# Query, key and position banks emptied in another word order, and an earlier first product of the attention scores

## The chip, the cores and the metric

The kernel runs on one core of one Trainium2 chip. The metric is the device time of one execution in microseconds, as the median of several runs. All data is float32.

## The reference

A small vision tower, one block deep, over 64 images of 3 x 96 x 96: a shifted-patch tokenizer (36 tokens of 192 features an image), one attention layer with relative positions, and a routed attention and feed-forward layer, with layer norms between.

```python
h = _L0_tok_ref(x, ...)                        # patches of 5 shifted copies, norm, product to 192
# attention: 12 heads of 16, S = 36 tokens
q = shape_heads(x @ Wq + bq); k = shape_heads(x @ Wk + bk); v = shape_heads(x @ Wv + bv)
pos_k = (rel_table @ Wpk + bpk)[ids]; pos_q = (rel_table @ Wpq + bpq)[ids]
scores = einsum('bhid,bhjd->bhij', q, k)
scores = scores + einsum('bhid,ijhd->bhij', q, pos_k)
scores = scores + einsum('ijhd,bhjd->bhij', pos_q, k)
attn = softmax(scores / sqrt(D * 3.0))
out = einsum('bhij,bhjd->bhid', attn, v) @ Wo + bo
h = _layernorm(h + out)
h = _layernorm(h + _L0_ffn_ref(h, ...))        # routed attention and feed-forward
```

The change touches the attention layer alone: the evictions of q and k, the copies of the position term of the keys, and the first product of the scores.

## The kernel before

Every engine has its own order of work, written out by hand, and semaphores join them. TensorE's matmuls write to `bank`, eight PSUM banks of 512 words on 128 partitions. The stages that matter here follow each other as below.

**Queries and keys (`qk_group` on TensorE).** There are 24 units: for each of six groups of three token tiles (i), two halves of the queries (unit 4i with m = 0, 4i + 1 with m = 1) and two of the keys (4i + 2, 4i + 3). A unit fills a pair of banks, 192 words of each; units 0 and 1 go first, then groups of three units share the six banks 0 to 5, and unit 23 comes alone. In a group the first halves of the products (L651) of all three units come ahead of the second halves (L657). The first half of unit u waits until unit u - 3 has been evicted from the same pair. Who evicts: ScalarE (L1576) takes units 4i and 4i + 2 in four evictions each and unit 4i + 3 in two, so 60 in all; VectorE (L1199, `q_high`) takes unit 4i + 1 in two. Each moves 64 partitions x 192 words out of a pair of banks, adds a bias column, and writes to `qd` (queries) or `kd` (keys), where the 36 tokens of an image lie next to each other and images 72 words apart for one parity r. A bank holds the words in the order token j, image b, parity r. The helpers `images` (destination) and `unit_out` (source) give the order in which both are walked: token side s (the bank of the pair), token j, and image b innermost, so that each next word is 72 words on in the destination and 2 on in the bank. In this stage VectorE (L1203), GpSimd (L1789) and later ScalarE (L1628) also make masked copies of the keys, once the keys are evicted.

**Position term of the keys (p2c).** 18 units of 432 words (L703, L728) go through banks 0 to 5. ScalarE copies the even units to `cA` and `cB` (L1618, L1622) and VectorE the odd ones (L1228, L1232). ScalarE walks head, token i, token j innermost: runs of three or six neighbours in the destination, words 144 apart in the bank (72 in the units of `cB`). VectorE walks j, head, i innermost: neighbours in the bank, words 144 apart in the destination. The copies stand between masked copies on VectorE. TensorE goes on to the first two tiles of values (`values(0)`, L690 and L694) when units 16 and 17 have been copied.

**Position term of the queries (c2p)** adds 18 further units to `cA` and `cB` (L1247, VectorE), and each sixth is written to `c_scratch` in device memory by SP and ScalarE's queue.

**Values.** 18 tiles in groups of 2, 4, 4, 4 and 4 (`VG`), with banks from `vbank`: the first group in banks 6 and 7, the others in turn in 6, 7, 0, 1 and in 2 to 5. The last group uses banks 2 to 5, the one before it 6, 7, 0 and 1. VectorE evicts each with a bias (L1221), ScalarE's queue writes them to `v_scratch`, and SP brings them back, re-ordered, as blocks (L491), each after a load of `c_scratch` (L481).

**Scores.** After all 18 evictions of values (`vz_ready`) a pipeline over 32 pairs of images begins: `scores(n)` (L756) into bank 0 or 1, for n under 3 filler products into bank 2 (`keep_clock`, L548), sum with `c_scratch` and row maximum on VectorE (L1276, L1279), subtraction on GpSimd (L1815), exponential on ScalarE (L1661), transposition (L765), copy (L1644), product with the values (`blend`, L776).

Of the kernel before, what the change touches and what calls it, by code (L numbers as in the profile page):

```python
# [13 lines left out]
GRID = 6  # L14
T = GRID * GRID
# [9 lines left out]
NT = B * T // P  # L25
TPR = NT // GRID
# [14 lines left out]
GC = 4 * T  # L41
# [12 lines left out]
def build(nc, x, wtok, gb, watt, wattp, wval, wout, colq, relt, wffn, w1, g2b2, w2, brow, col, bf1, br, cst, lower, out):  # L54
    with ExitStack() as ctx:
# [3 lines left out]
        def sem(name):  # L59
            return ctx.enter_context(nc.semaphore(name))  # L60
# [74 lines left out]
        cA = ax[:, 0:T * GC].rearrange("p (i c) -> p i c", i=T)  # L135
        cB = ax[:, T * GC:T * GC + T // 2 * GC].rearrange("p (i c) -> p i c", i=T // 2)
# [101 lines left out]
        bank = ctx.enter_context(nc.psum_tensor("bank", [P, 8, 512], F32))  # L238
# [50 lines left out]
        vz_ready = sem("vz_ready")  # L289
# [3 lines left out]
        p2c_dve = sem("p2c_dve")  # L293
# [93 lines left out]
        HC = CHUNK // 2  # L387
        QE_DVE = [(0, k) for k in range(6)]
        QE_ACT = [(1, k) for k in range(6)]
        VG = (0, 2, 6, 10, 14, 18)  # L390
# [4 lines left out]

        def images(blocks, r, i):

            return blocks[64 * r:64 * r + 64, r::2, GRID * i:GRID * i + GRID].rearrange("p b (s j) -> p s j b", s=2)

        def unit_out(u, h, r):  # L400

            return bank[64 * h:64 * h + 64, 2 * (u % 3):2 * (u % 3) + 2, 0:HC].rearrange("p s (j b r) -> p s j b r", j=TPR, r=2)[:, :, :, :, r]

        def keys_of(g, r, c):

# [137 lines left out]
        def _(pe):  # L543

            def keep_clock(products, b):

                for _ in range(products):
                    pe.matmul(bank[:, b, 0:P], ident, ident, start=True, stop=True)  # L548
# [161 lines left out]
            for u in range(T // 2):  # L710
                s, x = u // 3, u % 3
# [21 lines left out]
            for u in range(T // 2):  # L733
                s, x = u // 3, u % 3
# [17 lines left out]
            def scores(n):  # L752
                if n >= 2:
                    pe.wait_ge(s_sum, n - 1)
                for g in range(GQ):
                    mm = pe.matmul(bank[0:2 * T, n % 2, g * GC:(g + 1) * GC].rearrange("p (e j) -> p e j", e=4),  # L756
                                   qd[:, g, 2 * n:2 * n + 2, :].rearrange("p b t -> p (b t)"), ke[:, g, :, n, :], start=True, stop=True)
                mm.then_inc(s_ps, 1)

            def turn(n):  # L760
                if n >= 2:
                    pe.wait_ge(pt_sb, n - 1)
                pe.wait_ge(s_exp, n + 1)
                for k in range(4):
                    mm = pe.transpose(bank[0:H3 * T, 2 + n % 2, k * 2 * T:(k + 1) * 2 * T],  # L765
                                      sring[0:2 * T, n % NR, k * H3 * T:(k + 1) * H3 * T], ident[0:2 * T, 0:2 * T])
                mm.then_inc(pt_ps, 1)

            def blend(n):
                pe.wait_ge(pt_sb, n + 1)  # L770
                pe.wait_ge(v_in[n // 2 % 2], 48 * (n // 4 + 1))
                if n >= 2:
                    pe.wait_ge(s_nrm, n - 1)
                for k in range(4):
                    for ib in range(2):
                        mm = pe.matmul(bank[64 * ib:64 * ib + T, 6 + n % 2, k * VC:(k + 1) * VC],  # L776
                                       ptr[0:H3 * T, n % 2, k, T * ib:T * ib + T],
                                       vbd[0:H3 * T, n // 2 % 2, 2 * (n % 2) + ib, k, :], start=True, stop=True)
                mm.then_inc(o_ps, 1)

            def o_turn(n):
                pe.wait_ge(s_nrm, n + 1)
                if n >= 2:
                    pe.wait_ge(o_sb, n - 1)
                for m in range(2):
                    mm = pe.transpose(bank[0:HALF, 4 + n % 2, m * P:m * P + 100], osb[0:100, n % 2, m * HALF:(m + 1) * HALF],  # L786
                                      ident[0:100, 0:100])
                mm.then_inc(ot_ps, 1)

            pe.wait_ge(vz_ready, NT)  # L790
            pe.wait_ge(k_ready, 12 * GQ)
            pe.wait_ge(km_ready, 4 * GQ)
            for n in range(PAIRS + 5):
                if n < PAIRS:
                    scores(n)
                if n < 3:
                    keep_clock((2, 8, 8)[n], 2)
                if n == 4:
                    pe.wait_ge(sbank_zero, 1)
                if 0 <= n - 4 < PAIRS:  # L800
                    blend(n - 4)
                if n >= 5:
                    o_turn(n - 5)
                if 0 <= n - 3 < PAIRS:
                    turn(n - 3)
# [44 lines left out]
            for i in range(GRID):  # L850
                for m in range(2):
                    u = 2 * i + m
# [182 lines left out]
        def _(dve):  # L1035
# [159 lines left out]
            def q_high(i):  # L1195
                u = 4 * i + 1
                dve.wait_ge(qk_ps, u + 1)
                for r in range(2):
                    dve.tensor_scalar(images(qd[:, 2, :, :], r, i), unit_out(u, r, r), colqs[64 * r:64 * r + 64, 1:2], None,  # L1199
                                      ALU.add).then_inc(q1_ready, 1)  # L1200

            def masked(g, e, r, c):
                dve.tensor_scalar(ke[64 * r:64 * r + 64, g, e, :, 18 * c:18 * c + 18], keys_of(g, r, c),  # L1203
                                  hm4[64 * r:64 * r + 64, e:e + 1], None, ALU.mult).then_inc(k_ready, 1)
# [18 lines left out]
            for u in range(1, T // 2, 2):  # L1223
                s, x = u // 3, u % 3
                dve.wait_ge(p2c_ps, u + 1)
                if x < 2:
                    j0 = GRID * s + 3 * x
                    dve.tensor_copy(cA.rearrange("p i (h j) -> p j h i", h=4)[:, j0:j0 + 3, :, :],  # L1228
                                    bank[:, u % 6, 0:3 * GC].rearrange("p (j h i) -> p j h i", j=3, i=T)).then_inc(p2c_dve, 1)
                else:  # L1230
                    j0 = GRID * s
                    dve.tensor_copy(cB.rearrange("p i (h j) -> p j h i", h=4)[:, j0:j0 + GRID, :, :],  # L1232
                                    bank[:, u % 6, 0:3 * GC].rearrange("p (j h i) -> p j h i", j=GRID, h=4)).then_inc(p2c_dve, 1)
                if u == 1:
                    dve.wait_ge(kt_ready, 6 * GRID)
                for a in late[u // 2 + min(u // 2, 3):u // 2 + 1 + min(u // 2 + 1, 3)]:
                    masked(*a)
# [4 lines left out]
            for u in range(T // 2):  # L1242
                s, x = u // 3, u % 3
# [304 lines left out]
        def _(act):  # L1548
# [19 lines left out]
            def qk_out(u):  # L1568
                i, which, m = u // 4, u % 4 // 2, u % 2
                if not which and m:  # L1570
                    return
                act.wait_ge(qk_ps, u + 1)
                for g, h in ((0, 0), (1, 1)) if m == 0 else ((2, None),):
                    for r in range(2):
                        s0 = 64 * (r if h is None else h)
                        act.activation(images(kd[g] if which else qd[:, g, :, :], r, i), unit_out(u, s0 // 64, r), ACT.Identity,  # L1576
                                       bias=colqs[s0:s0 + 64, 2 * which + m:2 * which + m + 1]
                                       ).then_inc(kt_ready if which else q_ready, 1)
# [391 lines left out]
```

## Time and profile before

| | before |
|---|---|
| median of 3 runs | 506.2 us (505.58 to 507.23) |
| profiled execution | 504.28 us, its span 502.4 us |
| mean granted TensorE clock in it | 0.94 |
| TensorE matmul busy | 444.3 us (88%) |
| VectorE busy | 323.9 us (64%) |
| ScalarE busy | 191.4 us (38%) |
| GpSimd busy | 163.1 us (32%) |
| chain that ended last | TensorE 67%, VectorE 12%, ScalarE 10%, DMA 6% |

The profiled execution is one run; its own time is the span and 1.9 us around it. Busy times of the engines overlap, so they don't add up to the span. The chain is followed back from the last instruction, at each step to what released it.

### The profile page before, as it was taken

To read this page: it belongs to the slowest core of one execution; us is meant where nothing else is said; L and a number is where in the kernel's file an instruction comes from. 1 tells how busy PE (TensorE), PEld (TensorE's weight loads), DVE (VectorE), ACT (ScalarE), POOL (GpSimd) and SP (SyncE) were. 2 spreads that over 40 slices of the span, in tenths; PEclk is the share of its full clock that TensorE was granted. 3 is DMA by queue.
4 is the path that set the end of the run, shared out by engine and by line. 5 is a ranking of instruction groups with operands and counts; after the bars stand their busy time and mean duration, and the time that the engine had idled before them with its cause. 6 is when DMAs were issued, how large, how long until landed. Compare 5 with 4: busy or idle time off the path is not lost.

```text
span 502.4 us, 9534 instructions
## 1 busy us (share of the span) xinstructions
PE 444.3 (88%) x3774; PEld 393.1 (78%) x3774; DVE 323.9 (64%) x798; ACT 191.4 (38%) x372; POOL 163.1 (32%) x181
## 2 busy tenths in 40 slices
PE   3979999999776689999999878999799998999991
PEld 1759999999655479978888767866688987999990
DVE  3996696673314279756988837637179968576542
ACT  2712312201466784002766612448155243333310
POOL 0023303220723435903555404203032037243710
PEclk9999998999888799999999958999589999999996
DMA  8970300000040000696555560348000040000002
GB/s 333 427 307 1 90 1 1 1 18 0 0 142 0 0 3 1 159 263 152 97 106 93 84 212 26 119 144 151 8 1 2 1 137 3 0 19 29 20 31 47
DMA packets 58566, 40.56 MB, mean 81 GB/s; under 512 B 30586, under 2 KB 56058, under 8 KB 58010
## 3 DMA queue, kind: packets, MB, share of 16 engines
q1 hardware_dynamic: 52714, 33.79, 24.4%
q10 hardware_dynamic: 5552, 5.67, 3.4%
q8 instruction: 30, 0.49, 0.4%
q0 software_dynamic: 256, 0.49, 0.4%
q14 instruction: 14, 0.11, 0.1%
HBM read 26.87 MB, written 13.07 MB: 79 GB/s over the span
## 4 chain that ended last, share of the span: by engine, by line
PE 67%; DVE 12%; ACT 10%; DMA 6%; issue 3%; POOL 1%; SPq 1%; POOLq 0%; DVEq 0%; ACTq 0%
PE bank L562 16%; PE bank L1013 7%; PE bank L997 5%; ACT arena_x L1576 4%; PE bank L703 4%; PE bank L651 3%; PE bank L1002 3%; PE bank L756 3%; PE bank L814 3%; PE bank L776 2%; DMA arena_nn<-c_scratch 2%; PE bank L871 2%; PE bank L728 2%; PE bank L786 2%; PE bank L920 2%
## 5 line engine op out<-in xcount | busy, mean ns | idle before, releaser
L562 PE MATMUL bank<-arena_qk,arena_x 128*128 128x193 f32 x528 | 92.4, 334 | 4.0 <-DVE arena_x L1079 3.6
L562 PEld LDWEIGHTS bank<-arena_qk,arena_x 128*128 128x128 f32 x528 | 89.2, 195 | 5.9 <-issue 5.9
L1815 POOL TENSOR_TENSOR arena_nn<-arena_nn,st 72x432 f32<-72x432 f32 x32 | 29.1, 909 | 44.4 <-DVE st L1279 44.4
L651 PE MATMUL bank<-arena_ht,arena_x 128*128 128x192 f32 x96 | 25.8, 418 | 15.8 <-ACT arena_x L1576 7.4
L1013 PE MATMUL bank<-arena_qk,arena_x 128*128 128x192 f32 x216 | 38.6, 330 | 0.0
L1661 ACT ACTIVATE arena_nn<-arena_nn 72x432 f32<-72x432 f32 x32 | 18.0, 564 | 50.9 <-POOL arena_nn L1815 50.9
L1013 PEld LDWEIGHTS bank<-arena_qk,arena_x 128*128 128x128 f32 x216 | 34.9, 189 | 2.2 <-issue 2.2
L651 PEld LDWEIGHTS bank<-arena_ht,arena_x 128*128 128x128 f32 x96 | 20.4, 244 | 20.8 <-issue 20.7
L1740 ACT ACTIVATE arena_x<-bank,bf1s 128x384 f32<-128x384 f32 x36 | 18.3, 578 | 37.6 <-PE bank L1002 37.6
L1760 POOL TENSOR_TENSOR arena_qk<-arena_nn 128x512 f32<-128x512 f32 x6 | 8.0, 1334 | 69.0 <-DVE arena_nn L1087 69.0
L1199 DVE TENSOR_SCALAR arena_x<-bank,colqs 64x192 f32<-64x192 f32 x12 | 6.7, 561 | 35.7 <-PE bank L657 35.5
L756 PE MATMUL bank<-arena_qk,arena_x 128*72 128x144 f32 x192 | 28.9, 286 | 0.9 <-DVE arena_x L1221 0.9
L1576 ACT ACTIVATE arena_x<-bank,colqs 64x192 f32<-64x192 f32 x36 | 21.6, 601 | 16.8 <-PE bank L657 16.1
L997 PE MATMUL bank<-arena_ht,arena_qk 128*128 128x192 f32 x144 | 25.6, 328 | 1.5 <-ACT arena_ht L1733 1.3
L997 PEld LDWEIGHTS bank<-arena_ht,arena_qk 128*128 128x128 f32 x144 | 23.5, 190 | 2.3 <-ACT arena_ht L1733 1.9
L1820 POOL TENSOR_TENSOR lnb<-lnb,nhalf 128x3 f32<-128x3 f32 x11 | 9.5, 860 | 44.7 <-DVE lnb L1472 32.0
L1276 DVE TENSOR_TENSOR arena_nn<-bank,arena_nn 72x432 f32<-72x432 f32 x32 | 19.2, 600 | 6.8 <-DMA arena_nn<-c_scratch 4.1
L1837 POOL TENSOR_TENSOR arena_x<-arena_x,bias 128x192 f32<-128x192 f32 x18 | 13.3, 762 | 31.6 <-ACT arena_x L1703 25.4
L756 PEld LDWEIGHTS bank<-arena_qk,arena_x 128*72 128x72 f32 x192 | 22.5, 143 | 1.2 <-DVE arena_x L1221 1.2
L1558 ACT ACTIVATE arena_ring<-arena_x 128x1536 f32<-128x1536 f32 x12 | 17.5, 1481 | 13.3 <-DVE arena_nn L1087 12.2
L776 PEld LDWEIGHTS bank<-arena_ring 108*36 108x36 f32 x512 | 14.3, 116 | 9.4 <-ACT arena_ring L1644 9.0
L776 PE MATMUL bank<-arena_ring 108*36 108x51 f32 x512 | 18.8, 217 | 3.0 <-ACT arena_ring L1644 2.6
(230 smaller groups left out, 1013.7 us busy)
## 6 DMA issues: line engine op xcount, KB each, us to landing
arena_x<-in_x SPq DMA_DIRECT2D x3, 1536.0 KB, 19.6
arena_nn<-c_scratch SPq DMA_DIRECT2D x16, 243.0 KB
c_scratch<-arena_x SPq DMA_DIRECT2D x12, 216.0 KB, 4.3
arena_x<-in_x ACTq DMA_DIRECT2D x3, 768.0 KB, 7.5
arena_ht<-in_wtok SPq DMA_DIRECT2D x4, 576.0 KB, 11.2
arena_x<-in_x SPq DMA_DIRECT2D x1, 2304.0 KB, 29.1
chosen_scratch<-swb SPq DMA_DIRECT2D x2, 864.0 KB, 4.8
v_scratch<-arena_x ACTq DMA_DIRECT2D x6, 288.0 KB, 3.8
```

The lines of the kernel that those rows point to most:

```text
L562: mm = pe.matmul(bank[:, b, c0:c0 + D + 1], xs[:, slot(r), c, u, :], vw[:, a, u, c, :], start=(first and c == 0), stop=(last and c == CH - 1))
L651: pe.matmul(bank[:, 2 * (u % 3) + h, 0:HC], wqk[:, which, h, m * P:(m + 1) * P], ht[:, h, t0:t0 + HC], start=True, stop=False)
L703: mm = pe.matmul(bank[64 * g:64 * g + 64, b, c0:c0 + GC].rearrange("p (h w) -> p h w", w=T), src[g][:, :, t], bdt[:, side, g, :, T - 1 - t ...
L756: mm = pe.matmul(bank[0:2 * T, n % 2, g * GC:(g + 1) * GC].rearrange("p (e j) -> p e j", e=4), qd[:, g, 2 * n:2 * n + 2, :].rearrange("p b ...
L776: mm = pe.matmul(bank[64 * ib:64 * ib + T, 6 + n % 2, k * VC:(k + 1) * VC], ptr[0:H3 * T, n % 2, k, T * ib:T * ib + T], vbd[0:H3 * T, n // ...
L997: pe.matmul(bank[:, 2 * (k % 3) + h, 0:HC], w1s[:, h, k * P:(k + 1) * P], (n2a, n2b)[h][:, i * CHUNK:(i + 1) * CHUNK].rearrange("p (j h b) ...
L1013: mm = pe.matmul(bank[:, 6 + n % 2, 0:D], hid[:, i % 3, k, j * P:(j + 1) * P], w2s[:, k, :], start=(k == 0), stop=(k == FF // P - 1))
L1276: dve.tensor_tensor(sring[0:2 * T, n % NR, :], bank[0:2 * T, n % 2, 0:HT_COLS], cring[0:2 * T, n // 2 % 2, n % 2, :], ALU.add).then_inc(s_ ...
L1576: act.activation(images(kd[g] if which else qd[:, g, :, :], r, i), unit_out(u, s0 // 64, r), ACT.Identity, bias=colqs[s0:s0 + 64, 2 * whic ...
L1661: act.activation(sring[0:2 * T, n % NR, :], sring[0:2 * T, n % NR, :], ACT.Exp, scale=float((3 * DH) ** -0.5)).then_inc(s_exp, 1)
L1740: act.activation(hid[:, i % 3, k, :].rearrange("p (j h b) -> p h j b", h=2, b=B), bank[:, 2 * (k % 3):2 * (k % 3) + 2, 0:HC].rearrange("p ...
L1815: pool.tensor_tensor(sv, sv, mx[0:2 * T, n % NR, :].unsqueeze(2).to_broadcast([2 * T, H, T]), ALU.subtract).then_inc(s_sub, 1)
```

## The change

It changes the order in which the words of three kinds of evictions are walked. Every word still goes to the same place. For queries and keys (both engines) the token pair (s, j) becomes innermost, which is six neighbouring words in the destination, and in the bank a step of 64 words, or to the second bank of the pair, at each word. For VectorE's position copies j becomes innermost, as ScalarE has it already. On TensorE the wait for all 18 evictions of values ahead of `scores(0)` becomes one for the first 14, and the full wait comes behind `scores(0)`.

```diff
         def images(blocks, r, i):
 
-            return blocks[64 * r:64 * r + 64, r::2, GRID * i:GRID * i + GRID].rearrange("p b (s j) -> p s j b", s=2)
+            return blocks[64 * r:64 * r + 64, r::2, GRID * i:GRID * i + GRID].rearrange("p b (s j) -> p b s j", s=2)
 
         def unit_out(u, h, r):
 
-            return bank[64 * h:64 * h + 64, 2 * (u % 3):2 * (u % 3) + 2, 0:HC].rearrange("p s (j b r) -> p s j b r", j=TPR, r=2)[:, :, :, :, r]
+            return bank[64 * h:64 * h + 64, 2 * (u % 3):2 * (u % 3) + 2, 0:HC].rearrange("p s (j b r) -> p r b s j", j=TPR, r=2)[:, r, :, :, :]
@@ TensorE
-            pe.wait_ge(vz_ready, NT)
+            pe.wait_ge(vz_ready, VG[-2])
             pe.wait_ge(k_ready, 12 * GQ)
             pe.wait_ge(km_ready, 4 * GQ)
             for n in range(PAIRS + 5):
                 if n < PAIRS:
                     scores(n)
+                if n == 0:
+                    pe.wait_ge(vz_ready, NT)
                 if n < 3:
                     keep_clock((2, 8, 8)[n], 2)
@@ VectorE
                 if x < 2:
                     j0 = GRID * s + 3 * x
-                    dve.tensor_copy(cA.rearrange("p i (h j) -> p j h i", h=4)[:, j0:j0 + 3, :, :],
-                                    bank[:, u % 6, 0:3 * GC].rearrange("p (j h i) -> p j h i", j=3, i=T)).then_inc(p2c_dve, 1)
+                    dve.tensor_copy(cA.rearrange("p i (h j) -> p h i j", h=4)[:, :, :, j0:j0 + 3],
+                                    bank[:, u % 6, 0:3 * GC].rearrange("p (j h i) -> p h i j", j=3, i=T)).then_inc(p2c_dve, 1)
                 else:
                     j0 = GRID * s
-                    dve.tensor_copy(cB.rearrange("p i (h j) -> p j h i", h=4)[:, j0:j0 + GRID, :, :],
-                                    bank[:, u % 6, 0:3 * GC].rearrange("p (j h i) -> p j h i", j=GRID, h=4)).then_inc(p2c_dve, 1)
+                    dve.tensor_copy(cB.rearrange("p i (h j) -> p h i j", h=4)[:, :, :, j0:j0 + GRID],
+                                    bank[:, u % 6, 0:3 * GC].rearrange("p (j h i) -> p h i j", j=GRID, h=4)).then_inc(p2c_dve, 1)
```

## Rows read from the trace of the kernel before

**Rows 1.** The chain of waits, 120 to 260 us: start, duration, what.

```profile
by line: ACT arena_x L1576 13.8%; PE bank L703 13.2%; PE bank L651 11.1%; PE bank L756 6.5%; PE bank L728 6.0%; PE bank L690 4.9%; PE bank L657 4.5%; ACT arena_ring L1576 4.3%; PE bank L776 4.3%; PE bank L562 4.2%; ACT arena_nn L1576 3.4%; 
...
226.18 4.27 DMA v_scratch<-arena_x
...
231.94 3.78 DMA arena_nn<-c_scratch
```

**Rows 2.** Busy time of each engine, granted clock and DMA by stretch.

```profile
core 0: us, PE busy (x) PEld busy (x) DVE busy (x) ACT busy (x) POOL busy (x), PEclk, DMA share, GB/s
127.00:182.00 55.00, 37.22 (x199) 29.16 (x197) 18.69 (x39) 35.16 (x61) 23.99 (x16) 0.84 0.10 33
...
139.00:143.00 4.00, 2.91 (x9) 2.34 (x9) 0.00 (x0) 3.69 (x7) 2.71 (x2) 0.57 0.07 22
152.00:156.00 4.00, 3.28 (x10) 3.15 (x11) 0.00 (x0) 2.99 (x5) 0.00 (x0) 0.60 0.00 0
166.00:174.00 8.00, 6.76 (x27) 5.01 (x27) 1.80 (x4) 4.45 (x8) 3.46 (x2) 0.57 0.00 0
182.00:200.00 18.00, 17.92 (x290) 17.69 (x288) 17.29 (x24) 11.76 (x19) 11.23 (x6) 1.00 0.01 2
```

**Rows 3.** ScalarE's instructions in order of time: first and last of one round.

```profile
136.60 1.23 ACT L1576 ACTIVATE arena_x<-bank,colqs 64x192 f32<-64x192 f32 x2 [3.80 <-PE bank L657]
...
140.36 2.48 ACT L1576 ACTIVATE arena_x<-bank,colqs 64x192 f32<-64x192 f32 x4
```

**Rows 4.** Groups of ScalarE's instructions: busy us, mean ns of one.

```profile
L1576 ACT ACTIVATE arena_x<-bank,colqs 64x192 f32<-64x192 f32 x36 | 21.6, 601 | 16.8 <-PE bank L657 16.1
...
L1649 ACT COPY arena_ht<-bank 96x144 f32<-96x144 f32 x32 | 12.8, 399 | 1.6 <-PE bank L786 1.6
...
L1692 ACT ACTIVATE arena_qk<-bank,colb 96x384 f32<-96x384 f32 x12 | 6.9, 577 | 5.4 <-PE bank L858 5.4
...
L1688 ACT COPY arena_x<-bank 128x193 f32<-128x193 f32 x18 | 5.2, 317 | 5.0 <-PE bank L834 5.0
L1726 ACT COPY arena_x<-bank 72x512 f32<-72x512 f32 x8 | 4.6, 582 | 8.4 <-PE bank L935 8.4
...
L1618 ACT COPY arena_x<-bank 128x432 f32<-128x432 f32 x6 | 3.2, 528 | 2.7 <-PE bank L703 2.6
```

**Rows 5.** Groups of VectorE's instructions: busy us, mean ns of one.

```profile
L1279 DVE TENSOR_REDUCE st<-arena_nn 72x12 f32<-72x432 f32 x32 | 19.2, 599 | 1.1
...
L1247 DVE TENSOR_TENSOR arena_x<-bank,arena_x 128x432 f32<-128x432 f32 x18 | 10.9, 608 | 2.6 <-PE bank L703 0.4
...
L1440 DVE TENSOR_REDUCE arena_ring<-arena_qk 96x40 f32<-96x240 f32 x16 | 8.5, 573 | 0.3
...
L1199 DVE TENSOR_SCALAR arena_x<-bank,colqs 64x192 f32<-64x192 f32 x12 | 6.7, 561 | 35.7 <-PE bank L657 35.5
...
L1228 DVE COPY arena_x<-bank 128x432 f32<-128x432 f32 x6 | 5.5, 916 | 0.1
...
L1221 DVE TENSOR_TENSOR arena_x<-bank,bias 128x192 f32<-128x192 f32 x18 | 5.2, 351 | 6.0 <-PE bank L694 6.0
...
L1418 DVE TENSOR_TENSOR arena_ring<-bank,mx 128x432 f32<-128x432 f32 x2 | 2.6, 1284 | 0.1
```

**Rows 6.** TensorE's instructions in order of time; in brackets the idle time before.

```profile
142.99 0.89 PE L651 MATMUL bank<-arena_ht,arena_x 128*128 128x192 f32 x4 [0.87 <-ACT arena_x L1576]
143.81 1.25 PE L657 MATMUL bank<-arena_ht,arena_x 64*128 64x192 f32 x12
...
152.72 3.88 PE L651 MATMUL bank<-arena_ht,arena_x 128*128 128x192 f32 x12 [2.01 <-ACT arena_x L1576]
...
161.04 1.54 PE L651 MATMUL bank<-arena_ht,arena_x 128*128 128x192 f32 x8 [1.61 <-ACT arena_x L1576]
...
169.52 1.62 PE L651 MATMUL bank<-arena_ht,arena_x 128*128 128x192 f32 x4 [0.88 <-ACT arena_x L1576]
171.07 2.29 PE L657 MATMUL bank<-arena_ht,arena_x 64*128 64x192 f32 x12
...
200.90 0.92 PE L690 MATMUL bank<-arena_ring,arena_ht 128*128 128x192 f32 x4 [0.98 <-DVE arena_x L1232]
...
226.20 0.96 PE L756 MATMUL bank<-arena_qk,arena_x 128*72 128x144 f32 x6 [0.91 <-DVE arena_x L1221]
```

**Rows 7.** First sum on VectorE and first product with values on TensorE.

```profile
227.38 0.60 DVE L1276 TENSOR_TENSOR arena_nn<-bank,arena_nn 72x432 f32<-72x432 f32 x1 [0.68 <-DMA arena_nn<-c_scratch]
...
234.54 0.56 PE L776 MATMUL bank<-arena_ring 108*36 108x51 f32 x16 [0.17 <-DMA arena_ring<-v_scratch]
```

## The prediction

> **What bounds the kernel now.** I read the page first: TensorE is busy 88% of the span and leads the chain, so an eviction can pay only where TensorE waits for it. The chain of waits for 120 to 260 us [rows 1] shows where that is. Three entries of one line, the evictions at L1576, hold 13.8, 4.3 and 3.4% of these 140 us, 21.5% or 30.1 us. At 0.602 us each that is 50 of the 60 evictions of L1576. In the query and key stage (about 127 to 182 us) the reader is to see a ping-pong: TensorE is busy 37.2 and ScalarE 35.2 of 55 us [rows 2], because three pairs of banks are filled as a group, and the next group's first product into a pair waits until ScalarE has emptied it. From 182 to 200 us TensorE is busy 17.92 of 18 us [rows 2]: there it bounds alone, and the evictions lie beside it.
>
> The chain's evictions come in rounds of 4, 10, 6, 4, 6, 10, 6 and 4, read off ScalarE's order of work; one round of ten lasts from 136.60 to 142.84 us, so one step is 0.624 us: 0.602 and 0.022 of handover [rows 3].
>
> **Query and key banks, ScalarE.** The old walk writes words 72 apart and reads words 2 apart. The new one writes runs of six neighbours and reads with a hop at every word (64 apart, or into the next bank). No row has exactly that, so I price both sides. For a write without hops [rows 4]: the copies of 193 and 512 contiguous words, 317 and 582 ns, give 0.831 ns a word. L1692, the same operation with a bias column on 384 contiguous words, takes 577, so 192 words take 577 - 192 x 0.831 = 417 ns. The old 601 then holds 184 ns of stride, 0.96 a word. L1649, which reads neighbours and writes words 64 apart, has (399 - 276) / 144 = 0.85 a word (276 is 317 - 49 x 0.831), so the write side explains nearly all of it. For the read side there is L1618, the ScalarE form of the position copies: it already writes runs (of three) and reads words 144 apart, and takes 528 ns, where 432 contiguous words would take 317 + 239 x 0.831 = 516. The hop in the bank costs 12 ns in all. I take 417 ns; the bound from above is the read hop at VectorE's price in SBUF: L1440 takes 573 ns for 240 words read with a stride, L1279 599 for 432 in order; at one cycle a word (from these and L1247, about 1.04 ns) 240 would take 399, so 0.73 a word [rows 5], and 417 + 192 x 0.73 = 557 ns.
>
> Does another path come in when these steps shrink? TensorE's own share in each round is what stands between the last bank freed and ScalarE's next start: a first half of 0.89 us and the first unit of the second halves [rows 6]. At 0.44 a step a round of ten still has its fourth, sixth and tenth eviction 0.9 and 1.8 us apart, against 0.65 us for one unit's first half at the full clock (1.54 for two less 0.89 for one), so ScalarE stays last. The same holds for the rounds of six. VectorE's two evictions in a group (561 ns each) are done before the ScalarE eviction that the next product but one waits for. So the term is 50 x 0.184 = **-9.2 us**, with TensorE's parts as they are.
>
> **The clock.** In the profiled execution TensorE got about half speed in four of the groups: the granted clock was 0.57 from 139 to 143 us, 0.60 from 152 to 156, and 0.57 from 166 to 174 [rows 2], that is mostly the 1.2 GHz level; before most of these it had waited some 2 us for ScalarE. Two of them cost. The group at 152.72 took 3.88 us for three first halves [rows 6], against some 2.2. With new evictions, at half speed, its second halves begin 4 x 0.44 + 0.14 + 3.8 = 5.7 us after the round's first eviction; at full speed the round's other evictions end it, 8 x 0.44 + 0.14 + 0.8 = 4.5. The last group of the round of ten (169.52) has 1.62 in place of 0.89 and second halves of 2.29 in place of 1.25, of which a third stands before ScalarE's next start: 1.1 us. Together 2.3 us can come back, as the waits ahead of them shrink from 2.0 to 1.3 us; nothing proves that they will, and new half-speed groups may come elsewhere. I take **-1.0**, with -2.3 and +1.5 as ends (one more group at half speed costs about what each of these does).
>
> **Query banks, VectorE.** The L1199 evictions take 561 ns [rows 5]. They become 351 at best, the time of L1221 for 192 contiguous words, and may stay at 561 if the read hop takes the write hop's place. They hide behind ScalarE in every group: 0.
>
> **Position copies, VectorE.** Nine copies of 432 words take 916 ns (L1228). L1247, as many words from a bank in order, takes 608, so the stride is 0.71 a word. The new form has L1618's walk, where ScalarE pays almost nothing. VectorE has no row with a hop in a bank; the price lies between 608 and 916 or somewhat over. TensorE waits in this stage once: for the last copy, with 0.98 us idle [rows 6]. That gives 0.27 back at 608, nothing at 916. I take **-0.2**. If the copies grew by 0.2 each, VectorE, which is busy 17.29 of these 18 us [rows 2], would come out up to 9 x 0.2 = 1.8 late; that is the upper end.
>
> On this step the Trainium skill speaks against the change: "Vector Engine (DVE) Microarchitecture Reference", section 5.2, has a hop at every element cost about 0.65 of a cycle on whichever port makes it, read or write, and none between runs of two words or more. The write side and the SBUF read side of this trace agree (0.71 and 0.73 ns a word). By that rule, were it to hold for reads of a bank, this step's sum is 0 in place of -0.2.
>
> **The moved wait.** The first scores may start after 14 evictions of values, while the last four (TensorE now idles 0.91 us [rows 6]) are in work. Behind the full wait now stand the filler products and the second scores, which are released when they are today. But the first sum on VectorE waits 0.68 us longer than the scores, for the transfer of position scores; the first product with values, at 234.54, waits for v_scratch's way back [rows 7]; and the chain goes through v_scratch (4.27 us) and the next load of c_scratch (3.78) [rows 1]. These transfers start from the last value eviction and from the queue, which don't move. The cover is theirs; without it 0.8 us would be gained. I take **0**, between -0.2 (the 0.17 us that TensorE arrives late) and 0. No DMA is added, and no queue gets another order.
>
> **Sum.** -9.2 - 1.0 - 0.2 = -10.4 us. What follows the stage shifts as a whole: the masked keys on GpSimd and VectorE wait for the same evictions. The profiled execution took 504.28 us, its span 502.4 and 1.9 around it; it would take 493.9. The median of the runs shown is 506.2, 1.9 above it, so the median would be **495.8**.
>
> **Rivals.**
> The read hop costs what the write hop did. L1440 speaks for it, L1618 against it. Evictions take 557 ns, 50 x 0.044 = 2.2 us gained: 504.0. The same page and section of the Trainium skill would say this. Chance 0.06.
> Runs of six are priced halfway, 0.50 us an eviction: 50 x 0.1 = 5 gained, 501.2. L1618 with shorter runs speaks against it. Chance 0.05.
> TensorE becomes the bound: it gets half speed in more groups, because it has no fewer waits, only shorter ones. Three groups at 1.1 to 1.5 us each take back 4: 500. The half-speed rows speak for it, its higher busy share against. Chance 0.07.
> On the other side: a read that hops, partly into the second bank, costs more than the old stride. The dearest read of a bank in this trace is L1418, 1284 ns for 432 words against 608 in order, 1.56 a word [rows 5]. At 417 + 192 x 1.56 = 717 ns, 50 x 0.116 is 5.8 more: 512.0. It decides from 601 ns on; from 631 it can be measured. L1618 speaks against it. Chance 0.03.
> The walk changes nothing that the engine feels: 506.2. Chance 0.02.
>
> **Numbers.** The forecast has 0.77. Its own ends are -12.0 (-9.2, -2.3, -0.3, -0.2) and, with 0.45 an eviction (-7.6), +1.5 and 0, -6.1. The rivals near it reach to 501. Leaving out 2 in 10 I take 493.2 to 499.8. A change under 0.3%, 1.5 us, can't be told from none. Faster: 0.94; the same: 0.03; slower: 0.03.
>
> **What would show it.** L1576 near 420 ns (557 or more: the read hop); the last product of L657 near 171 us, not 182; L1228 between 610 and 920 and TensorE idle 0.7 or 1.0 us ahead of L690; the granted clock from 127 to 171 us above 0.84; from the last value eviction on, all distances as before. The forecast is wrong if the L1576 rows stay long, or if they shorten and TensorE at half speed fills the time.

## The result and the profile after

| | before | after |
|---|---|---|
| median | 506.12 us (505.58 to 507.23, 4 runs) | 492.04 us (490.92 to 493.49, 4 runs) |
| profiled execution | 504.28 us, span 502.4 | 490.92 us, span 489.1 |
| mean granted TensorE clock | 0.94 | 0.97 |
| ScalarE busy | 191.4 us | 183.3 us |

The ratio is 0.972, 95% interval 0.969 to 0.975. The change makes the kernel 14.1 us faster, where 10.4 was forecast with 493.2 as the lower end: the sign and the way the time is saved came as predicted, the size lies outside the range. Some executions of one and the same kernel are longer, at a lower granted clock; the ratios leave these out, so that a ratio and the medians can differ, and three of the profiles used below (moved wait alone, position copies alone, short fillers) are of such executions.

The first reading is the price of one eviction, from the groups of ScalarE's and VectorE's instructions (busy us, mean ns), against [rows 4] and [rows 5]:

```profile
L1578 ACT ACTIVATE arena_x<-bank,colqs 64x192 f32<-64x192 f32 x36 | 15.3, 424 | 13.6 <-PE bank L657 12.9
...
L1620 ACT COPY arena_x<-bank 128x432 f32<-128x432 f32 x6 | 3.2, 527 | 3.1 <-PE bank L703 3.1
```

```profile
L1201 DVE TENSOR_SCALAR arena_x<-bank,colqs 64x192 f32<-64x192 f32 x12 | 5.0, 416 | 24.6 <-PE bank L657 24.4
L1230 DVE COPY arena_x<-bank 128x432 f32<-128x432 f32 x6 | 4.2, 692 | 1.4 <-PE bank L703 1.3
L1234 DVE COPY arena_x<-bank 128x432 f32<-128x432 f32 x3 | 1.8, 607 | 1.1 <-PE bank L728 0.9
```

ScalarE's evictions fell from 601 to 424 ns, VectorE's from 561 to 416, VectorE's copies from 916 to 692 (runs of three) and from 910 to 607 (L1232, L1234, runs of six). The last is the time of 432 words read in order (L1247, 608): reading a bank with a hop at every word cost VectorE nothing that can be seen.

The second reading is TensorE's order of time in the query and key stage, against [rows 6]; idle time before in brackets:

```profile
129.83 2.12 PE L651 MATMUL bank<-arena_ht,arena_x 128*128 128x192 f32 x12
...
145.12 1.54 PE L651 MATMUL bank<-arena_ht,arena_x 128*128 128x192 f32 x8 [1.32 <-ACT arena_x L1578]
...
147.73 1.25 PE L657 MATMUL bank<-arena_ht,arena_x 64*128 64x192 f32 x12
...
157.92 0.89 PE L651 MATMUL bank<-arena_ht,arena_x 128*128 128x192 f32 x4 [0.92 <-ACT arena_x L1578]
...
185.82 0.92 PE L690 MATMUL bank<-arena_ring,arena_ht 128*128 128x192 f32 x4 [0.71 <-DVE arena_x L1234]
```

The group that took 3.88 us after a wait of 2.01 now finds a wait of 1.32 and runs at full speed, and so does the one at 157.92 (0.89 where it was 1.62). The row to notice is the first: the kernel before had this group at half speed too (granted clock 0.57 from 132 to 136 us), and the prediction does not name it. The group itself waits for nothing; the transposition just ahead of it had waited 1.60 us for a copy that ScalarE makes behind its first four evictions, and 0.89 us after the change:

```profile
131.98 0.30 PE L620 MATMUL bank<-cs,nat 128*128 128x128 f32 x1 [1.60 <-ACT arena_ht L1609]
...
132.23 3.80 PE L651 MATMUL bank<-arena_ht,arena_x 128*128 128x192 f32 x12
```

By stretches, against [rows 2], the granted clock is 1.00 in the whole stage:

```profile
127.00:167.00 40.00, 28.51 (x189) 21.55 (x186) 14.90 (x31) 25.11 (x60) 23.46 (x16) 1.00 0.13 45
167.00:185.00 18.00, 18.00 (x292) 17.73 (x290) 15.19 (x24) 10.86 (x19) 12.14 (x6) 1.00 0.01 3
```

The third reading is the start of the scores, against [rows 7]:

```profile
210.14 0.96 PE L756 MATMUL bank<-arena_qk,arena_x 128*72 128x144 f32 x6
...
219.80 0.56 PE L776 MATMUL bank<-arena_ring 108*36 108x51 f32 x16 [1.21 <-DMA arena_ring<-v_scratch]
```

```profile
213.00 0.60 DVE L1278 TENSOR_TENSOR arena_nn<-bank,arena_nn 72x432 f32<-72x432 f32 x1 [1.38 <-DMA arena_nn<-c_scratch]
```

The first scores no longer wait for a value eviction. What TensorE gains there it waits ahead of the first product with values (1.21 us in place of 0.17), and VectorE's first sum waits 1.38 in place of 0.68: the transfers set the pace, as forecast.

The 13.3 us between the two spans divide as follows. "The stage" is from the start of ScalarE's first eviction of the queries to the first product of the position term; the experiments use it too, since it is free of what happens elsewhere.

| stretch | before | after | difference |
|---|---|---|---|
| start to the first query eviction | 129.0 | 127.3 | -1.7 |
| the stage | 53.1 | 40.0 | -13.2 |
| position term to the first values (L690) | 18.8 | 18.6 | -0.2 |
| first values to the last attention transposition | 93.4 | 94.5 | +1.1 |
| from there to the end | 208.1 | 208.8 | +0.7 |

The first row has nothing to do with the change: the tokenizer's products ran at 0.97 of the clock in one profile and at 1.00 in the other, and other profiles of both walks fall on either side (127.1 to 129.1). So 1.7 us of the difference between these two profiles are luck. The last two rows are transfers and clock, and scatter too. (Differences are taken before rounding.)

### The profile page after: what moved, and what is told of

It is laid out like the page before. It is cut to its first block, busy times and chain, and to the rows that moved or that the text cites. A ratio compares the mean times of both kernels' runs of the same rounds, so it can differ in the third digit from the quotient of the medians.

```text
span 489.1 us, 9534 instructions
## 1 busy us (share of the span) xinstructions
PE 433.0 (89%) x3774; PEld 382.4 (78%) x3774; DVE 319.4 (65%) x798; ACT 183.3 (37%) x372; POOL 167.0 (34%) x181
## 4 chain that ended last, share of the span: by engine, by line
PE 63%; DVE 12%; ACT 8%; DMA 7%; issue 4%; POOL 2%; SPq 1%; POOLq 0%; DVEq 0%; ACTq 0%
PE bank L562 13%; PE bank L1015 7%; PE bank L999 5%; PE bank L703 4%; DMA arena_nn<-c_scratch 3%; ACT arena_x L1578 3%; PE bank L1004 3%; PE bank L816 3%; PE bank L651 2%; PE bank L873 2%; PE bank L756 2%; PE bank L947 2%; PE bank L776 2%; PE bank L728 2%; PE bank L922 2%
## 5 line engine op out<-in xcount | busy, mean ns | idle before, releaser
L562 PE MATMUL bank<-arena_qk,arena_x 128*128 128x193 f32 x528 | 89.4, 327 | 4.7 <-DVE arena_x L1081 4.0
L562 PEld LDWEIGHTS bank<-arena_qk,arena_x 128*128 128x128 f32 x528 | 86.2, 189 | 6.3 <-issue 6.3
L1663 ACT ACTIVATE arena_nn<-arena_nn 72x432 f32<-72x432 f32 x32 | 18.0, 564 | 51.8 <-POOL arena_nn L1817 51.8
L1015 PEld LDWEIGHTS bank<-arena_qk,arena_x 128*128 128x128 f32 x216 | 34.9, 189 | 2.2 <-issue 2.2
L651 PE MATMUL bank<-arena_ht,arena_x 128*128 128x192 f32 x96 | 20.0, 339 | 10.2 <-ACT arena_x L1578 5.4
L651 PEld LDWEIGHTS bank<-arena_ht,arena_x 128*128 128x128 f32 x96 | 15.1, 189 | 14.7 <-issue 14.7
L1839 POOL TENSOR_TENSOR arena_x<-arena_x,bias 128x192 f32<-128x192 f32 x18 | 16.1, 936 | 29.5 <-ACT arena_x L1705 23.2
L1560 ACT ACTIVATE arena_ring<-arena_x 128x1536 f32<-128x1536 f32 x12 | 17.6, 1482 | 13.3 <-DVE arena_nn L1089 12.4
L1201 DVE TENSOR_SCALAR arena_x<-bank,colqs 64x192 f32<-64x192 f32 x12 | 5.0, 416 | 24.6 <-PE bank L657 24.4
L1611 ACT COPY arena_ht<-bank 128x256 f32<-128x256 f32 x18 | 6.6, 373 | 36.9 <-PE bank L621 36.9
```

What stands on the lines that cost most here:

```text
L562: mm = pe.matmul(bank[:, b, c0:c0 + D + 1], xs[:, slot(r), c, u, :], vw[:, a, u, c, :], start=(first and c == 0), stop=(last and c == CH - 1))
L651: pe.matmul(bank[:, 2 * (u % 3) + h, 0:HC], wqk[:, which, h, m * P:(m + 1) * P], ht[:, h, t0:t0 + HC], start=True, stop=False)
L1015: mm = pe.matmul(bank[:, 6 + n % 2, 0:D], hid[:, i % 3, k, j * P:(j + 1) * P], w2s[:, k, :], start=(k == 0), stop=(k == FF // P - 1))
L1560: act.activation(sq[:, o % 2, :, :].rearrange("p c q -> p (c q)"), xs[:, slot(r), :, :, :].rearrange("p c u q -> p (c u q)"), ACT.Square). ...
L1663: act.activation(sring[0:2 * T, n % NR, :], sring[0:2 * T, n % NR, :], ACT.Exp, scale=float((3 * DH) ** -0.5)).then_inc(s_exp, 1)
```

## The experiments

The kernel before ran again beside each of three groups of experiments, with medians of 503.6, 505.0 and 505.2 us (23, 17 and 11 runs; 500.2 to 512.8), so single runs scatter by more than 1%. Ratios are to the before of the same group. For parts of a few microseconds the stage is the finer measure; each stage time is of one profile.

| kernel | median us | ratio, 95% interval | the stage, us | ScalarE / VectorE eviction, ns |
|---|---|---|---|---|
| before | 506.1 | 1 | 53.1 | 601 / 561 |
| q and k walk alone | 493.0 | 0.978 (0.973 to 0.983) | 40.0 | 424 / 416 |
| moved wait alone | 503.7 | 0.995 (0.991 to 0.999) | 53.6 | 601 / 561 |
| position copies alone | 503.6 | 0.996 (0.991 to 1.000) | 54.0 | 601 / 560 |
| old walk, long fillers | 500.5 | 0.984 (0.975 to 0.993) | 51.5 | 602 / 564 |
| old walk, short fillers | 500.4 | 0.987 (0.983 to 0.991) | 51.8 | 602 / 564 |
| old walk, fillers in every wait | 499.3 | 0.990 (0.984 to 0.996) | 49.6 | 604 / 563 |
| changed kernel again | 493.5 | 0.977 (0.973 to 0.982) | 40.0 | 425 / 416 |
| runs of three | 492.9 | 0.977 (0.971 to 0.982) | 41.4 | 450 / 423 |
| near hops | 496.8 | 0.984 (0.978 to 0.990) | 45.7 | 498 / 458 |
| new walk on ScalarE alone | 493.3 | 0.980 (0.974 to 0.986) | 40.0 | 424 / 561 |
| keys to VectorE | 486.3 | 0.966 (0.961 to 0.972) | 37.1 | 424 / 416 |
| keys to VectorE, filler | 484.2 | 0.963 (0.958 to 0.969) | 37.1 | 425 / 416 |

**The parts by themselves.** The first kernel takes only `images` and `unit_out` from the diff.

> The kernel before with the new walk in the query and key evictions alone. Theory A (ScalarE's evictions and TensorE's clock together): nearly the whole change, 13 to 14 us faster than before (about 492.5), evictions of ScalarE near 425 ns, no group of the query and key stage at half speed. Rival B (part of the gain comes from the copies or the moved wait): 2 us or more short of the changed kernel, 494.5 or above.

The second takes only the moved wait, the third only VectorE's copies.

> The kernel before with the moved wait alone. Theory A: within 0.5 us of before (506), the scores of the first pair 0.8 us earlier and the first sum where it was. Rival B: 1 to 3 us faster, because the pipeline of the scores starts earlier.

> The kernel before with VectorE's position copies in the new walk alone. Theory A: 0.2 to 0.3 us faster (505.8), copies at 610 to 700 ns, TensorE's wait ahead of the first values 0.7 in place of 1.0 us. Rival B: 1 us or more faster, because the copies delayed something that the trace of before does not show.

The walk alone gives 0.978 and the whole stage gain; by the medians it is 10.6 us faster where 13 to 14 were expected, and at 493.0 it stays under rival B's 494.5. The other two have medians within 0.2 us of before; their intervals reach to 0.999 and 1.000, so a gain of up to 1% in one of them isn't excluded by the times, but their profiles show none: from the last four evictions of values (L1221) to the first transposition of finished attention (L786) it is 12.5 us with the moved wait against 12.6 before.

The profile of the walk alone held something that I had not foreseen. TensorE at the end of the position term:

```profile
186.86 0.92 PE L690 MATMUL bank<-arena_ring,arena_ht 128*128 128x192 f32 x4 [1.63 <-DVE arena_x L1232]
187.71 0.60 PE L694 MATMUL bank<-arena_ring,arena_ht 64*128 64x192 f32 x4
188.24 2.98 PE L703 MATMUL bank<-bdt,arena_x 128*64 128x144 f32 x24
191.00 1.40 PE L745 MATMUL bank<-bdt,arena_x 128*64 128x144 f32 x12
```

With the stage shorter, VectorE comes out of its masked keys later in relation to TensorE: its first position copy starts 2.67 us after the first product of the position term, where it was 1.93. The old 0.9 us copies don't catch up, and TensorE waits 1.63 us instead of 0.98; then it runs the next products at half speed, 2.98 and 1.40 us, where the changed kernel has

```profile
187.19 1.76 PE L703 MATMUL bank<-bdt,arena_x 128*64 128x144 f32 x24
188.78 0.91 PE L745 MATMUL bank<-bdt,arena_x 128*64 128x144 f32 x12
```

In the stretch the copies are worth 0.9 us of wait and 1.7 of clock behind it (2.98 + 1.40 - 1.76 - 0.91) when the walk is there, and 0.2 to 0.3 when it isn't. A second profile with the walk and the old copies, that of the new walk on ScalarE alone (below), shows the same: 1.60 us of wait, then 3.16 and 1.11. The times of whole kernels can't tell it (0.978 for the walk alone, 0.972 and 0.977 for the whole change).

**How much of the gain is clock.** The old walk with filler products in TensorE's waits: the evictions stay as dear, and only the clock can change.

```diff
+                if jj == 2:
+                    keep_clock(12, 4)
                 h_turn(TPR * (GRID - 1) + jj)
             for u in range(2, 4 * GRID, 3):
+                if u == 5:
+                    pe.wait_ge(ht_ready, NT)
+                keep_clock({5: 14, 8: 4, 11: 14, 14: 4, 17: 14, 23: 14}.get(u, 0), 6)
```

> The kernel before with the old walk everywhere, and filler products in TensorE's waits of the query and key stage (12 ahead of the last transposition, 14 or 4 ahead of each group of three units), which compute nothing that is used. Theory A (half speed in three groups cost some 4 us, and waits bring it): these groups run at full speed, 2 to 4 us faster than before, about 503; ScalarE's evictions stay at 601 ns. Rival C (the half-speed stretches lie beside ScalarE's work and cost nothing, so the gain is all in the evictions): the clock rises in the stage and the time stays within 1 us of before.

The groups ran at full speed, but one filler takes 0.23 us, twice what I had counted, and the first transposition and the last unit came some 2 us late in all (an estimate from TensorE's rows). So the stage says 51.5 with the fillers' own cost in it. The ratio (0.984, at most 0.993) excludes rival C's "within 1 us"; the stage lost only 1.6 us, so most of that gain lies elsewhere in the kernel. Fewer fillers next (6 ahead of the transposition, and 8, 2, 8, 3, 8, 0, 8):

> The old walk everywhere, with fewer filler products than in the run before (6 ahead of the last transposition, 8, 2, 8, 3, 8, 0 and 8 ahead of the groups), so that they fit into TensorE's waits. Theory A: from ScalarE's first eviction to the first product of the position term (53.1 us in the profile before, 51.6 with the longer fillers, of which some 2 us were fillers that came out late) it takes 49.6 us at full speed; so 3.5 us of the change are clock and the other 9.6 are evictions. Rival D (the longer fillers' 1.5 us are all that the clock is worth): 51.5 us again.

The stage took 51.8 us, which looks like rival D. TensorE's rows say otherwise:

```profile
139.46 1.30 PE L651 MATMUL bank<-arena_ht,arena_x 128*128 128x192 f32 x4 [1.62 <-ACT arena_x L1581]
140.69 2.29 PE L657 MATMUL bank<-arena_ht,arena_x 64*128 64x192 f32 x12
...
166.69 1.23 PE L651 MATMUL bank<-arena_ht,arena_x 128*128 128x192 f32 x4 [1.61 <-ACT arena_x L1581]
167.85 2.29 PE L657 MATMUL bank<-arena_ht,arena_x 64*128 64x192 f32 x12
```

Two groups still had a wait of 1.6 us in their middle and fell to half speed there (a third, at 158.20, had a wait of 1.61 and kept full speed). The third kernel puts fillers there too, at the head of the loop over the units of `qk_group`, and keeps the 6 ahead of the last transposition (the `keep_clock` line is wrapped here):

```diff
                 for u in units:
                     i, which, m = u // 4, u % 4 // 2, u % 2
+                    keep_clock({5: 8, 7: 6, 8: 2, 9: 2, 11: 8, 13: 3, 14: 3, 15: 6,
+                                17: 8, 19: 6, 20: 2, 21: 3, 23: 8}.get(u, 0), 6)
```

> The old walk, with filler products also inside the groups of three, ahead of the units that wait for ScalarE. The fillers of the run before left 1.6 us waits inside two groups, and both groups fell to half speed. Theory A: no group at half speed, and from ScalarE's first eviction to the first product of the position term 49.6 us, 3.5 to 4 less than without fillers (53.1 to 54.0 in three profiles of the old walk). Rival D: 51 us or more at full clock.

```profile
130.48 2.12 PE L652 MATMUL bank<-arena_ht,arena_x 128*128 128x192 f32 x12
...
139.56 0.89 PE L652 MATMUL bank<-arena_ht,arena_x 128*128 128x192 f32 x4 [0.28 <-ACT arena_x L1581]
140.38 1.25 PE L658 MATMUL bank<-arena_ht,arena_x 64*128 64x192 f32 x12
```

No wait is over 0.4 us, no group slow, and the stage takes 49.6 us, as theory A has it. Against the 53.1 us of the profile before, the clock is worth 3.5 us of the stage. (The two other profiles of the old walk without fillers, 53.6 and 54.0, would say 4.0 and 4.4; I go by the 3.5.) The whole-kernel ratio, 0.990 (0.984 to 0.996), agrees and is too wide to size it.

**What in the walk costs.** Two further orders of the same six words of an image, in the changed kernel. Runs of three: `p s b j`, the bank of the pair outermost.

> The changed kernel once more, on the chip that the others of this call run on. 12 to 14 us faster than before; ScalarE's first eviction to the first product of the position term 40.0 us; no group of that stage at half speed.

The stage and the clock came as expected; the gain is 11.5 us by the medians (0.973 to 0.982), a little short of 12 to 14.

> The changed kernel with another order in the query and key evictions: in the destination runs of three neighbours (images next, then the bank of the pair), in the bank hops of 64 words without a change of bank between neighbours. Theory A (what costs is a write without a neighbour, not the read hop): evictions within 15 ns of the changed kernel's 425 and 416, time within 1.5 us of it. Rival E (runs must be long, or aligned to a pair of words): 450 to 500 ns, 1 to 4 us slower than the changed kernel.

Near hops: `p b j s`, the bank of the pair innermost, so that writes go 3 on or 2 back.

> The changed kernel with its query and key evictions in a third order: the bank of the pair innermost, so that each write goes 3 words on or 2 back inside the same six words, and each read into the other bank. Theory A (a write needs a neighbour that is adjacent): 560 to 600 ns on ScalarE, 8 to 10 us slower than the changed kernel. Rival G (it is enough that writes stay near each other): within 30 ns of 425, and the changed kernel's time.

| order, innermost last | write steps, words | ScalarE ns | VectorE ns |
|---|---|---|---|
| s j b (before) | 72 | 601 | 561 |
| b j s (near hops) | 3, -2 | 498 | 458 |
| s b j (runs of three) | 1, 1, 70 | 450 | 423 |
| b s j (changed) | 1 in runs of six | 424 | 416 |

Neither theory A nor rival G fits the near hops: they cost 74 and 42 ns above the runs of six, well under half of what steps of 72 cost. How much of this is the write is not shown, for this order also reads from the other bank at every word, where the changed one does so at every third. And runs of three are not free (26 ns on ScalarE), so theory A's 15 ns failed there, and 450 ns is the lower edge of rival E; the time of the kernel is within 1.5 us of the changed one's. The stage follows the prices: 41.4 - 40.0 is 1.4 us, and so is 54 x 0.026 (54 is the number of evictions on the path at full speed, from the ledger below).

For the near hops it follows only in part: 45.7 - 40.0 is 5.7 us, and 54 x 0.074 is 4.0. The rest is mostly clock, for the first group of three ran at half speed again (3.56 us against 2.12):

```profile
129.77 0.45 PE L620 MATMUL bank<-cs,nat 128*128 128x128 f32 x1 [1.20 <-ACT arena_ht L1611]
...
130.22 3.56 PE L651 MATMUL bank<-arena_ht,arena_x 128*128 128x192 f32 x12
```

**VectorE's share.** The old walk on VectorE's query evictions, the new on ScalarE's.

> The kernel before with the new walk in ScalarE's query and key evictions alone; VectorE's keep 561 ns. Theory A (VectorE's are hidden): ScalarE's first eviction to the first product of the position term within 0.4 us of the 40.0 that it takes with both. Rival H: 1 us or more longer, since VectorE's evictions, too, free a pair that TensorE waits for.

The stage takes 40.0 us with evictions of 561 ns on VectorE: they are hidden.

**A version that beats both.** The evictions of units 4i + 3 go to VectorE, with a semaphore of their own, which TensorE and the masked copies of keys now wait for too; some of VectorE's masked copies come ahead of these evictions. The two places at its heart:

```diff
+            def k_high(i):
+                u = 4 * i + 3
+                dve.wait_ge(qk_ps, u + 1)
+                for r in range(2):
+                    dve.tensor_scalar(images(kd[2], r, i), unit_out(u, r, r), colqs[64 * r:64 * r + 64, 3:4], None,
+                                      ALU.add).then_inc(k1_ready, 1)
...
             def qk_out(u):
                 i, which, m = u // 4, u % 4 // 2, u % 2
-                if not which and m:
+                if m:
                     return
```

> The changed kernel with the key units of the second half (two evictions of each six token groups) moved from ScalarE to VectorE. Theory A (ScalarE's evictions still end most of TensorE's waits): rounds of 10 and 6 become 8 and 4, of which some 3 us come back before TensorE's own products bound; 489 on the scale where the changed kernel has 492. Rival F (the stage is bound by TensorE now, or VectorE's masked keys come late and delay the position copies): within 1 us of the changed kernel, or slower.

The stage takes 37.1 us, 2.9 less, as expected. The time fell by more, from a ratio of 0.977 to 0.966, which the stage doesn't account for. A place where the two profiles differ: TensorE's wait for the gathered rows of the routed layer was 1.96 us with full speed behind it here, and in the profile of the changed kernel beside it 2.85 with half speed. Whether the edit or chance made that difference is not shown. These are its rows, and then those of the changed kernel:

```profile
338.02 0.88 PE L897 MATMUL bank<-cs,arena_ring 128*96 128x128 f32 x6 [1.96 <-DMA arena_ring<-normed_scratch,idx]
338.83 3.27 PE L883 MATMUL bank<-arena_ring,arena_nn 128*96 128x64 f32 x36
341.94 2.35 PE L905 MATMUL bank<-arena_x,arena_qk 96*96 96x320 f32 x8
```

```profile
341.43 1.47 PE L893 MATMUL bank<-cs,arena_ring 128*96 128x128 f32 x6 [2.85 <-DMA arena_ring<-normed_scratch,idx]
342.83 6.02 PE L879 MATMUL bank<-arena_ring,arena_nn 128*96 128x64 f32 x36
348.64 4.53 PE L901 MATMUL bank<-arena_x,arena_qk 96*96 96x320 f32 x8
```

The last kernel puts `keep_clock(10, 3)` ahead of that wait, itself behind a wait until bank 3 has been emptied.

> The kernel with the second half of the keys evicted by VectorE, and 10 filler products in TensorE's wait for the gathered rows of the routed layer. In the profiles so far that wait was 2.9 us with half speed behind it (L877 and L899 of the kernel before: 5.95 and 4.33 us), or 2.0 us without (3.2 and 2.2). Theory: the half-speed stretch is gone in every execution, 2 to 5 us off the median of the kernel with the moved key evictions (0.966 of before becomes 0.958 or less) and a narrower spread. Rival: the fillers come out late or the clock falls elsewhere, within 1 us of it.

```profile
337.20 2.45 PE L549 MATMUL bank<-cs 128*128 128x128 f32 x20
339.49 0.84 PE L899 MATMUL bank<-cs,arena_ring 128*96 128x128 f32 x6
340.26 3.27 PE L883 MATMUL bank<-arena_ring,arena_nn 128*96 128x64 f32 x36
```

Its profile has full speed there, and its runs lie between 483.9 and 488.4 us where those without the filler went from 482.4 to 489.7. The medians differ by 2.1 us and the intervals overlap, so that the filler makes it faster is likely and not shown. The expected ratio of 0.958 was not reached (0.963), and two of the six runs were at 488.3 and 488.4, so that the half speed is gone in every execution isn't shown either. At 484.2 us it is the fastest kernel of the study by median.

## Why the prediction was wrong, point by point

**ScalarE's evictions: right.** 417 ns forecast, 424 measured. From start to start a step was 0.627 us and is 0.450, so 0.177 are saved where 0.184 was used. The two prices behind it, the write from contiguous rows and the read from L1618, held. At 50 evictions the term is 50 x 0.177 = 8.9 us, forecast as 9.2. (The 1.04 ns a word in the upper bound does not come out of the rows it names; L1221 and L1247 give (608 - 351) / 240 = 1.07, and the bound would be 561 in place of 557.)

**The clock: this is the step that failed.** The sum had -1.0 for it, with -2.3 as its end. What is left of the stage's 13.2 us is 4.3, and another measure, the old walk with fillers, gives 3.5. The prediction lists half-speed groups from 139 us on and says that "two of them cost". The group at 132.23, ahead of all that it lists, stood on the path as well: 3.80 us there, 2.12 after, 1.7 us (and 2.12 with the old walk and fillers ahead of the transposition). The other two gave 1.2 us (forecast 1.2) and 1.4 (forecast 1.1). The three make 4.3. Of the 2.3 us that it had counted the sum then took less than half, because nothing proved that they would come. With the first group in and all three in full, the sum would be 506.2 - 9.2 - 4.0 - 0.2 = 492.8, against 492.0 measured.

That the missing group explains the stage is shown by its rows. That it explains the whole miss of the range is not: 1.7 us of the difference between the two profiles came from the start of the kernel, where nothing was changed, and the same kernel gained 11.5 us, and not 14.1, when it ran again. The forecast of 10.4 us lies inside the interval of that second comparison (9.3 to 13.9 us). The stage is the firmer measure: 10.2 us forecast for it, 13.1 to 13.2 measured (53.1 before; 40.0 in the profiles of the changed kernel, of the same again and of the walk alone).

Order matters in this ledger, and both orders give nearly the same total: with the old clock first, 50 evictions were on the path, because in one slow group four lay beside TensorE; at full speed 54 are. 53.1 - 3.5 = 49.6, less 54 x 0.177 = 9.6, is 40.0, as measured.

**"Nothing proves that they will": too careful here.** The waits shrank from 2.0 to 1.3 us as the prediction says, and in all four profiles with both the 424 ns evictions and the old share of work on ScalarE no group of the stage was at half speed. It is not a matter of course, though: with evictions of 498 ns (near hops) one group was.

**VectorE's query evictions: right** (0; shown by the new walk on ScalarE alone).

**Position copies: right by themselves, incomplete in combination.** TensorE's wait went from 0.98 to 0.71, -0.27 where -0.2 was taken. But the cover of that step moved: with the walk and without the copies, the wait would have grown to 1.63 us with half speed behind it. The prediction named the masked keys beside the copies and priced only slower copies, not a VectorE that arrives later in relation to TensorE. The rule that it set against the step is from the Trainium skill, "Vector Engine (DVE) Microarchitecture Reference", section 5.2: a hop at every element costs about 0.65 of a cycle on whichever port makes it. The traces agree for VectorE's writes in steps of 144 and 72 words (0.71 and 0.76 ns a word above runs of six), have less for steps of 3 and 2 (0.22), and do not agree for reads of a bank: 607 ns for 432 hopping reads, 608 in order. The rows of that section are of VectorE in SBUF; the rival that carried the rule over to ScalarE's reads of a bank had 557 ns, and 424 came.

**The moved wait: right.** 0 forecast; the gain is waited off at the two transfers. The times leave room for a gain of up to 1%.

**The rivals.** The read hop at the write hop's price would have left the evictions at 557 ns, halfway runs at 500, the dear read at 717; all three fell with 424. TensorE at half speed in more groups, which had 0.07, went the other way: there were none. The row behind the dear read, L1418, is no price of a walk: the same instruction, unchanged, took 1472 ns in the profile after.

## What to carry to other kernels

A walk that an eviction makes in the destination is worth a look before any rescheduling: here the nearest rows with contiguous words and the same operation priced it within 2%. When a stall on TensorE shrinks, every slow group of the stretch has to be walked with its own before and after, and not only those behind the longest stalls, for the clock came to a third of this gain. And a step that hides behind another engine's backlog must be priced again after the stage ahead of it gets shorter.

## What the runs showed of the hardware that was not expected

A read of a bank that changes place at every word, with a change of bank at every third, cost neither ScalarE nor VectorE anything that can be seen (424 ns where 417 was worked out without hops; 607 and 608 on VectorE within one bank). Writes of single words cost by how far they go: on ScalarE 0.92 ns a word for steps of 72 words and at most 0.39 for steps of 3 and 2, each against runs of six; "at most", since the second order also changes the bank that it reads at every word. On VectorE copies in runs of three took 692 ns and in runs of six 607.

TensorE fell to half speed behind waits of 1.2 to 2.0 us for ScalarE in this stage, of 1.6 us in the copies' stretch and, in 10 of 13 profiles without filler there, behind the wait for gathered rows (1.4 to 3.2 us; the three that kept full speed had waited 1.0, 1.4 and 2.0). But it kept full speed behind other waits as long: 1.61 and 2.03 us at 161.04 and 180.73 in the profile before. So one wait alone doesn't decide it, and what else does is left open. From the gathered rows on, the same products of TensorE took 12.8 us at half speed and 6.8 at full (profiles of the changed kernel again and of the keys on VectorE). That is as large as the scatter between runs of one and the same kernel; that it makes this scatter is not shown.
